# A causal mask added in PSUM by matrix products, in place of a select on GpSimd

## What was changed

The select on POOL is dropped, and the value products wait for the exponentials directly. In its place four bf16 products a batch are put ahead of the second scores: their stationary tile is the mask (126x126, -1e30 above the diagonal), and what moves is the identity, repeated for the three heads of a bank (378 columns). They start the accumulation in PSUM, and the score products add to it in the causal attention; in the other attention, which shares the function, nothing changes.

```diff
             def causal_slot(s):
                 if inside(s + 5):
                     attention_tokens("a", s + 5)
-                if inside(s):
-                    probs = prt[:, s % 2].rearrange("p j (c t) -> p (j c) t", t=T)
-                    pool.wait_ge(S("a_p"), s + 1)
-                    nc.gpsimd.affine_select(probs, probs, [[0, HEADS], [1, T]], ALU.is_ge, 0.0, base=0,
-                                            channel_multiplier=-1).then_inc(S("a_sel"), 1)
...
                 pe.wait_ge(S(n + "_qpt"), k + 1)
                 if inside(k + 1):
                     pe.wait_ge(S(n + "_m"), 2 * k + 4)
+                if n == "a":
+                    eyes = identb[0:T, 0:T].unsqueeze(1).to_broadcast([T, NQ, T])
+                    for j in range(QB):
+                        mm(bank[0:T, j, 0:SB], causal[:, 0:T], eyes, start=True, stop=False, skip_group_check=True)
                 for c in range(NQ):
                     cols = slice(c * T, c * T + T)
                     for j in range(QB):
-                        ins = mm(bank[0:T, j, cols], qkt[strip1(j), k % 3, 1, cols], qpt[strip1(j), cols], start=True, stop=True)
+                        ins = mm(bank[0:T, j, cols], qkt[strip1(j), k % 3, 1, cols], qpt[strip1(j), cols],
+                                 start=(n == "g"), stop=True, skip_group_check=True)
                 ins.then_inc(S(n + "_st"), 1)
...
             def values(n, k):
 
-                pe.wait_ge(S("a_sel" if n == "a" else "g_p"), k + 1)
+                pe.wait_ge(S(n + "_p"), k + 1)
                 if inside(k - 1):
                     pe.wait_ge(S(n + "_sum"), k)
```

## The program it belongs to

```python
    Q = _rope(x @ W_q.T, cos, sin)
    K = _rope(x @ W_k.T, cos, sin)
    V = x @ W_v.T
    ...
    scores = jnp.einsum('bthd,bshd->bhts', Qh, Kh) / jnp.sqrt(jnp.float32(HEAD_DIM))
    mask = jnp.triu(jnp.ones((t, t), bool), k=1)
    scores = jnp.where(mask[None, None], -jnp.inf, scores)
    attn = jax.nn.softmax(scores, axis=-1)
    out = jnp.einsum('bhts,bshd->bthd', attn, Vh).reshape(b, t, d)
    return out @ W_o.T
```

## The kernel as it stood

| what | value |
|---|---|
| median of 3 runs | 1195.9 us (1189.88 to 1200.55) |
| profiled execution, its own time | 1198.94 us |
| its span in the trace | 1197.2 us |
| TensorE busy over the span | 1031.3 us (86%) |
| VectorE busy | 491.7 us (41%) |
| ScalarE busy | 317.6 us (27%) |
| POOL busy | 213.0 us (18%) |
| mean granted TensorE clock | 0.836 |
| exponentials (both attentions), L933 | 32 of 1431 ns |
| selects on POOL, L289 | 16 of 1528 ns |

### Its profile

One profiled execution on the slowest core, in us unless ns is written; L12 is line 12 of the kernel. 1 busy time (PEld: TensorE's weight loads), 2 busy tenths in 40 slices (PEclk: granted clock), 3 DMA queues, 4 the chain that ended last, 5 costly groups with the idle time before them and its releaser, 6 DMA issues.

```text
span 1197.2 us, 16604 instructions
## 1 busy us (share of the span) xinstructions
PE 1031.3 (86%) x6480; PEld 762.5 (64%) x6480; DVE 491.7 (41%) x1341; ACT 317.6 (27%) x529; POOL 213.0 (18%) x191
## 2 busy tenths in 40 slices
PE   4960199999699699959999599999599999999996
PEld 4960078888466445446877377887366666767674
DVE  2454566666323223415565145555212222320312
ACT  0000132333132222314554244444122222222211
POOL 7501223332200000021332233332000000000000
PEclk9995555555599759979999699998589999999998
DMA  9752000000000000000000000000000000000000
GB/s 260 172 133 85 5 1 0 0 0 1 0 1 0 1 0 0 1 0 2 2 2 2 1 2 2 2 2 2 1 0 1 1 13 0 13 0 0 13 1 14
DMA packets 9419, 21.89 MB, mean 18 GB/s; under 512 B 2970, under 2 KB 6792, under 8 KB 8809
## 3 DMA queue, kind: packets, MB, share of 16 engines
q10 hardware_dynamic: 3158, 8.76, 2.8%
q1 hardware_dynamic: 4350, 10.32, 2.8%
q0 software_dynamic: 1856, 2.04, 0.9%
HBM read 18.14 MB, written 1.55 MB: 16 GB/s over the span
## 4 chain that ended last, share of the span: by engine, by line
PE 49%; issue 32%; DVE 9%; POOL 6%; DMA 2%; ACT 1%; ACTq 1%; DVEq 0%; SPq 0%; POOLq 0%
PE bank L1088 6%; PE bank L1256 5%; PE bank L1078 4%; PE bank L1057 3%; PE bank L1041 3%; PE bank L1105 3%; PE bank L1155 2%; PE bank L1195 2%; PE bank L1183 2%; PE bank L1231 2%; PE bank L1251 2%; POOL rstd L270 2%; PE bank L1209 2%; DMA stream<-x 2%; POOL txt L258 1%
## 5 line engine op out<-in xcount | busy, mean ns | idle before, releaser
L1088 PE MATMUL bank<-xtg,w_m 96*128 96x504 f32 x384 | 169.2, 597 | 0.0
L1399 PE MATMUL bank<-w_m,work 128*126 128x192 f32 x768 | 130.7, 328 | 0.0
L1399 PEld LDWEIGHTS bank<-w_m,work 128*126 128x126 f32 x768 | 125.1, 188 | 8.8 <-issue 8.8
L995 ACT ACTIVATE work<-bank,w_mb 128x504 f32<-128x504 f32 x96 | 65.3, 680 | 242.7 <-PE bank L1088 242.7
L1088 PEld LDWEIGHTS bank<-xtg,w_m 96*128 96x128 f32 x384 | 73.1, 193 | 82.7 <-issue 82.6
L784 DVE SCALAR_TENSOR_TENSOR work<-bank,pe_,work 126x192 f32<-126x192 f32 x48 | 20.1, 418 | 160.8 <-PE bank L1399 119.9
L270 POOL TENSOR_TENSOR rstd<-var,halves 126x16 f32<-126x16 f32 (+3 forms) x12 | 26.1, 2171 | 314.3 <-DVE var L375 314.3
L1015 PE MATMUL bank<-work,p_sb 128*119 128x192 f32 x384 | 64.7, 333 | 15.9 <-DVE work L421 15.9
L1015 PEld LDWEIGHTS bank<-work,p_sb 128*119 128x119 f32 x384 | 64.4, 188 | 15.9 <-issue 15.9
L340 POOL TENSOR_TENSOR rstd<-var,halves 126x4 f32<-126x4 f32 x4 | 4.0, 1006 | 324.2 <-DVE var L375 324.2
L1068 PE MATMUL bank<-ident,xs 126*96 126x126 f32 x32 | 10.2, 422 | 58.4 <-DVE xs L486 58.4
(11 more groups left out here) (220 smaller groups left out, 1778.9 us busy)
## 6 DMA issues: line engine op xcount, KB each, us to landing
w_m<-m_w ACTq DMA_DIRECT2D x2, 2304.0 KB, 18.3
p_sb<-p SPq DMA_DIRECT2D x8, 384.0 KB, 12.6
work<-tokw SPq DMA_DIRECT2D x1, 2880.0 KB, 11.2
out<-stream SPq DMA_DIRECT2D x4, 378.0 KB
vec<-vecs SPq DMA_DIRECT2D x1, 1323.0 KB
w_f<-f_w ACTq DMA_DIRECT2D x2, 576.0 KB
stream<-txt SPq DMA_DIRECT2D x1, 924.0 KB
w_x<-x_w ACTq DMA_DIRECT2D x2, 384.0 KB
```

The source lines that it names most:

```text
L995: nc.scalar.activation(hid[:, f, :], bank[:, 2 + f % 2, 0:GT], ACT.Relu, bias=w_mb1[:, e, f:f + 1]).then_inc(S("m_hid"), 1)
L1088: ins = mm(bank[:, 2 + f % 2, 0:GT], w[:, c, f * 128:(f + 1) * 128], xtg[0:KC, c, :], start=(c == 0), stop=(c == NK - 1))
L1399: ins = mm(bank[0:T, 4 + t, 0:D], hid[:, f, t * T:(t + 1) * T], w_m2[:, e, f, :], start=(f == 0), stop=(f == FC - 1))
```

## Measured

Run time went up by 1.0%.

In 11 runs of each kernel, in turn, the kernel before took 1199.19 us (median) and the kernel after 1207.82 us. The ratio is 1.0105, with a 95% interval of 1.0071 to 1.0139: 12.6 us longer, between 8.5 and 16.7 us. It is the ratio of the means, 1197.07 and 1209.62 us; the medians lie 8.6 us apart. The profiled execution of the kernel after took 1212.34 us, with a span of 1210.5 us and a mean granted TensorE clock of 0.837.

The account below looks back on a forecast made before the run. TensorE was taken to bound the causal attention: 10.2 us added for mask products, 1.6 us removed with the select, 8.6 us longer, 1195.9 + 8.6 = 1204.5 us; 8 times in 10 between 1196 and 1213 us.

Parts of the forecast that it names:

- This step of the prediction: Causal attention: TensorE is the limit, busy 20.00 of 20 us at clock 1.00, so added products lengthen its own order.
- The price of a group: Four added mask products ahead of the second scores: 0.64 us a batch, 16 x 0.64 = 10.2 us added.
- The select: 1.6 us were forecast: Sixteen selects of 1.53 us removed from POOL in the causal attention: 1.6 us gained, at the stage's two ends.
- Adding in PSUM costs nothing: Second scores adding to PSUM instead of starting there: no cost, since both kinds of scores take 0.87 us a batch.
- The way to a time that is not slower: Full clock at the causal attention's end and next stage's ramp: most of 10 us come back, kernel near 1196 us.
- The way above 1215 us: Causal attention: the denser stage could lose its full clock for a stretch, and the kernel end above 1215 us.

## Review

### Why the prediction was right, and where its sum was not

The forecast was 1204.5 us, 8.6 us more; measured were 1207.82 us against 1199.19 us, a ratio of 1.0105 (1.0071 to 1.0139), which is 12.6 us by the means. The time lies in the forecast range. The ratio is just over the 1% within which it was put with a chance of 0.70, and its interval lies on both sides of 1%. That the medians are 8.6 us apart, to the tenth as forecast, is luck: by the traces the sum lacked three terms, and what it forecast as 8.6 us comes to some 15 us.

**The main cause.** The four mask products a batch are paid in full, because TensorE has no idle time in the causal attention: it is busy for 20.00 of 20 us at a granted clock of 1.00, before and after. One batch went from 7.83 to 8.61 us in the chain of waits. That TensorE's own time is paid, wherever the products stand, was shown by putting four products of the same size at another place of the slot, where they masked nothing and nothing waited for them: the batch went to 8.47 us and the kernel to 1.0074 (1.0032 to 1.0116) of the time before. Later exponentials aren't the cost: from the second scores to the first scores that follow it is 3.82 us in the kernel before, in the kernel after and in this one, with no wait in between. This step of the prediction was right.

**The price of a group: mis-sized.** The forecast took 0.64 us a batch from the mask products of the first scores, 16 x 0.64 = 10.2 us. The group measured 0.78 us, 16 x 0.78 = 12.5 us. A product costs 0.16 us at either place. The other 0.14 us are one more change in how the array is used. The value products work on strips of columns, the second scores on strips of rows, and before there was one step between them, of 0.2 us. The mask products use the whole array, so now there are two changes: the first product behind the value products takes 0.05 us more than 0.16, the step to the second scores 0.09 us more. The mask products of the first scores have such a step to row strips behind them too, but the transposes ahead of them use the whole array as they do, so they add no change. With the group issued twice in a row the second four cost 0.64 us, and between neighbours that use the whole array the group costs 0.64 us. The row that the price came from was of the right product between other neighbours. The Trainium skill, "TensorEngine Tiling (Array Packing)", section Key Properties, says that changing the tiling mode, and not just the tile, drains TensorE. The steps here agree: 0.21 us from the first mask product to the second and 0.25 us out of the group, against 0.16 us within.

**The select: 1.6 us were forecast, next to none came.** The step read waits of weight loads for POOL, 1.6 us in all at both ends of the stage, as time on the path. Both waits were at the end, and the products behind those loads waited for something that ended later, VectorE's residual sum: 1.6 us over 3 waits, with the select and without it. Without the select the loads stand idle for as long, 5.3 us in all. With the select put back beside the mask products the batch stayed at 8.61 us, from the first to the last value products it took 121.82 us against 121.81 us, and the chain at the end of the stage ran through the residual sum (682.55 us, 0.37 us long) and not through POOL. What the select did cost stood elsewhere: beside the first of them a sum on VectorE took 1.46 us against 0.56 us without the select, and TensorE waited 0.24 us for it, once.

**Adding in PSUM costs nothing: right.** The 24 products of the second scores take 0.87 us whether they start in PSUM or add to it.

**The clock: named on both sides, and neither came as named.** The way to a time that is not slower was a full clock at the end of the stage. In one execution of the kernel after it did stay at 0.99 from 660 to 680 us, where it had been 0.72, but fell to 0.50 behind it: the half-clock stretch (1.2 GHz of 2.4) moved on with the work. The way above 1215 us was a loss of clock in the denser stage, which kept its 1.00 in the steady part. What happened instead is 4.5 us in the last layer, whose instructions are unchanged: 338.93 and 338.95 us in two executions of the kernel before, 343.37 and 343.59 us in two of the kernel after, with a mean granted clock of 0.96 and 0.95. It isn't the products as such: with a select done four times, no product added and TensorE idle between batches, the last layer took 343.68 us too. In the eight executions traced it goes with a longer causal attention, in six of six, and is missing in both of the kernel before; these began the last layer at 855 and 858 us, the others at 861 us or later, so its place in time isn't ruled out. What sets it is open.

**The sum.** Sixteen groups at 0.78 us are 12.5 us, the last layer is 4.5 us. From the first to the last value products, fifteen batches, it took 110.09 us in both executions of the kernel before and 121.81 and 121.97 us in those of the kernel after, 11.8 us more. The causal attention as a whole, with its ends partly at half clock, grew from 154.38 and 157.04 us to 166.72 and 166.57 us, 10.9 us in the mean. With the last layer that makes 15.4 us by the traces, inside the interval of the timed runs, whose middle is 12.6 us; the runs don't tell these two apart. The forecast's 8.6 us lacked three terms: 2.3 us for the edges of the group, 1.6 us that the select didn't return, and the last layer's 4.5 us; the ends of the stage gave 1.6 us of it back (12.5 less 10.9). Of this, 0.8 us is the first batch's group, which made the start of the stage no longer (36.24 and 38.44 us up to the first value products, then 38.36 and 36.09 us); the other 0.8 us lie behind the last value products, 8.05 and 8.51 us before, 6.55 and 8.51 us after, and so rest on one execution.

### What to carry to other kernels

Before moving work from a slack engine to TensorE, look at the chain of waits of that stage: here POOL's 1.53 us a batch cost nothing, and TensorE's 0.78 us a batch cost 0.78 us. Take the price of a group of products from a row with the same neighbours, and count the changes between the whole array and strips that it adds: here one more cost 0.14 us a batch, beside 0.64 us for the products. A wait beside an engine's name counts only if no other wait of the same instruction ends later: look whether that engine is a piece of the chain.

### What the runs showed of the hardware that was not expected

- The same layer of the same kernel differs by 10.6 us between executions through the clock alone: the routed feed-forward took 119.43 us at a granted clock of 0.79 and 108.84 us at 0.87, with all its 336 matrix products in both.
- A layer whose instructions don't change can come out slower by the clock beside a change two layers ahead: the last layer had 343.1 to 343.7 us in six executions of five longer kernels and 338.9 us in two of the kernel before. In the kernel after, the granted clock was 0.91 from 1040 to 1060 us, where TensorE was busy for all 20.00 us. What sets this is open.
- Idle time in the steady stage cost clock as well as time: with TensorE waiting for POOL in each batch, the granted clock of the causal attention was 0.76, against 0.91 and 0.89 in two executions without it, and 24 value products took 1.28 us in one batch and 0.78 us in the next.
- A select on POOL can slow VectorE down beside it: the same sum of 126x384 numbers took 1.46 us while the first select of the stage ran, 0.56 us in the kernel without the select, and 0.87 us with the select put back, where it began later beside it.
